# The last ten of sixteen experts: activation read from PSUM, its minimum moved into DVE's product, the up half clipped by DVE instead of GpSimd

## The edit

For experts 6 to 15 (DIRECT = 6) ScalarE no longer runs the gate's Relu: the activation reads the gate bank in PSUM, with scale and bias, and writes glu. The limit of the gate is applied behind it, as a minimum with GLU_TOP inside DVE's product (AC.e). The clip of the up half for these experts (MN.e) is a DVE instruction, which also takes off LIMIT + 1. PE waits for the activation instead of the Relu before it overwrites a gate bank. All four lists have new orders, over the whole kernel; shown are the ends of the lists.

```diff
@@ -34,6 +34,7 @@
 ALPHA, LIMIT = 1.702, 7.0
+GLU_TOP = float(np.float32(LIMIT / (1.0 + np.exp(-ALPHA * LIMIT))))
...
 TENSOR_ORDER = 
...
-bi.3 D.0 G.5 D.1 G.6 D.2 U.6 D.3 U.7 G.7 G.8 D.4 U.8 G.9 D.5 U.9 G.10 U.10 D.6 D.7 U.11 D.8 G.11 U.12 G.12 D.9 U.13 D.10 G.13
-U.14 D.11 G.14 D.12 U.15 G.15 D.13 D.14 D.15
+x2.3 rT.0 lg.3 U.0.2 G.0.2 U.1.2 bi.0 G.1.2 U.2.2 U.3.2 rT.1 U.4 rT.2 idle.4.2 U.5 bi.1 G.2.2 idle.4.4 rT.3 bi.2 bi.3 D.0 G.3.2
+G.4 D.1 G.5 D.2 U.6 D.3 U.7 G.6 G.7 D.4 U.8 U.9 G.8 U.10 D.5 U.11 D.6 G.9 G.10 U.12 D.7 U.13 G.11 D.8 D.9 G.12 U.14 G.13 U.15
+G.14 D.10 D.11 G.15 D.12 D.13 D.14 D.15
...
 SCALAR_ORDER = 
...
-RG.1.2 RG.2.2 lexp.3 rT.0 rT.1 GL.0 rT.2 rT.3 GL.1 RG.3.2 GL.2 RG.4 GL.3 RU.4 GL.4 RG.5 RU.5 RG.6 GL.5 RU.6 RG.7 RU.7 GL.6 RU.8
-RG.8 GL.7 GL.8 RG.9 RU.9 GL.9 RG.10 RU.10 RU.11 GL.10 RG.11 GL.11 RG.12 GL.12 RU.12 RU.13 RG.13 RU.14 GL.13 RG.14 GL.14 RU.15
-RG.15 GL.15
+RU.3.2 rT.1 GL.0 RG.1.2 rT.2 rT.3 GL.1 RG.2.2 GL.2 RG.3.2 GL.3 RG.4 RU.4 RU.5 GL.4 RG.5 RU.6 RU.7 GL.5 GL.6 RU.8 GL.7 RU.9 GL.8
+RU.10 RU.11 GL.9 GL.10 RU.12 RU.13 GL.11 GL.12 RU.14 RU.15 GL.13 GL.14 GL.15
...
 VECTOR_ORDER = 
...
-M.5.2 M.5.3 cut.5 M.6.0 M.6.1 cut.6 M.7.0 on.0 M.7.1 cut.7 lo.0 x1.0 on.1 x2n.0 lo.1 x1.1 on.2 x2n.1 lo.2 lo.3 lo.4 x1.2 on.3
-x2n.2 lg.0 x1.3 lo.5 x2n.3 lg.1 cs.0 x2l.3 cs.1 rt.0 lg.2 lg.3 rt.1 cs.2 cs.3 rt.2 bi.0 rt.3 bi.1 AC.0 bi.2 AC.1 bi.3 AC.2 AD.0
-AC.3 AD.1 AD.2 AC.4 AD.3 lo.6 AC.5 AD.4 AC.6 AD.5 AC.7 lo.7 AC.8 AD.6 AD.7 AC.9 AC.10 AD.8 AD.9 AC.11 AD.10 AC.12 AD.11 AC.13
-AD.12 AC.14 AD.13 AC.15 AD.14 AD.15
+M.2.7 M.3.0 M.3.1 M.3.2 wm M.3.3 M.3.4 M.3.5 wtop wsq cut.2 wsc M.3.6 M.3.7 M.4.0 M.4.1 cut.3 M.4.2 lo.0 M.4.3 M.5.0 M.5.1 M.5.2
+cut.4 M.5.3 lo.1 cut.5 M.6.0 M.6.1 cut.6 lo.2 M.7.0 lo.3 on.0 M.7.1 cut.7 x1.0 on.1 x2n.0 x1.1 on.2 x2n.1 lo.4 x1.2 lg.0 x2n.2
+cs.0 on.3 lo.5 lo.6 x1.3 rt.0 lg.1 x2n.3 lg.2 cs.1 x2l.3 cs.2 lg.3 rt.1 bi.0 rt.2 lo.7 cs.3 rt.3 bi.1 AC.0 bi.2 bi.3 AC.1 AD.0
+AC.2 AD.1 AC.3 AD.2 AC.4 AD.3 MN.6 AC.5 AD.4 AC.6 MN.7 MN.8 AC.7 AC.8 MN.9 AD.5 MN.10 AD.6 MN.11 AC.9 MN.12 AD.7 AC.10 AD.8
+AC.11 AD.9 AC.12 MN.13 MN.14 AD.10 AC.13 AD.11 MN.15 AC.14 AD.12 AC.15 AD.13 AD.14 AD.15
...
 POOL_ORDER = 
...
-rs.3 MN.0 MN.1 MN.2 MN.3 hi.6 MN.4 MN.5 hi.7 MN.6 MN.7 MN.8 MN.9 MN.10 MN.11 MN.12 MN.13 MN.14 MN.15
+hi.5 hi.6 sel.2.0.0 sel.2.0.1 sel.2.1.0 sel.2.1.1 rs.0 sel.3.0.0 sel.3.0.1 sel.3.1.0 rs.1 sel.3.1.1 pad x2l.0 x2l.1 rs.2 x2l.2
+hi.7 rs.3 MN.0 MN.1 MN.2 MN.3 MN.4 MN.5
...
@@ -161,7 +161,7 @@
 
 
 
-SPLIT = 4
+SPLIT, DIRECT = 4, 6
 PART_TILES = ((0, 1), (2,), (3,))
 PARTS = [(e, part) for part in range(len(PART_TILES)) for e in range(SPLIT)]
 TOKENS = {None: slice(0, S)}
@@ -316,8 +316,8 @@
             sem(n) for n in ("root_done", "inv_done", "scale_done", "low_w", "biases"))
         high_w = [sem(f"high_w{c}") for c in range(E // 2)]
 
-        gate_mm, up_mm, relu_done, low_done, clip_done, glu_done, act_done, down_mm, acc_done, y_rdy, out_done = (
-            sem(n) for n in ("gate_mm", "up_mm", "relu_done", "low_done", "clip_done", "glu_done", "act_done", "down_mm", "acc_done",
+        gate_mm, up_mm, relu_done, low_done, clip_done, late_clip, glu_done, act_done, down_mm, acc_done, y_rdy, out_done = (
+            sem(n) for n in ("gate_mm", "up_mm", "relu_done", "low_done", "clip_done", "late_clip", "glu_done", "act_done", "down_mm", "acc_done",
                              "y_rdy", "out_done"))
 
         def cols(i):
@@ -662,7 +662,9 @@
                 if e % 2 == 0:
                     pe.wait_ge(low_w, e // 2 + 1)
                 await_inputs(e, part)
-                if last_of_bank(e, part):
+                if e >= DIRECT + 2:
+                    pe.wait_ge(glu_done, e - 1)
+                elif last_of_bank(e, part):
                     pe.wait_ge(relu_done, last_of_bank(e, part))
                 first_products(e, 0, ps_s[:, e % 2, :], TOKENS[part]).then_inc(gate_mm, 1)
 
@@ -800,9 +802,15 @@
                 act.first(a.activation(low[:, e % RING, at], ps_s[:, 2 + e % 2, at], ACT.Relu, bias=up_b[:, e:e + 1], scale=w_neg[:])).then_inc(low_done, 1)
 
             def gated(e):
-                act.wait_ge(relu_done, turns(e))
-                act.wait_ge(const_rdy, 6)
-                act.first(a.activation(glu[:, e % RING], glu[:, e % RING], ACT.Gelu_apprx_sigmoid, bias=limit[:], scale=-1.0)).then_inc(glu_done, 1)
+                if e < DIRECT:
+                    act.wait_ge(relu_done, turns(e))
+                    act.wait_ge(const_rdy, 6)
+                    act.first(a.activation(glu[:, e % RING], glu[:, e % RING], ACT.Gelu_apprx_sigmoid, bias=limit[:], scale=-1.0)).then_inc(glu_done, 1)
+                    return
+                act.wait_ge(gate_mm, turns(e))
+                act.wait_ge(act_done, e - RING + 1)
+                act.first(a.activation(glu[:, e % RING], ps_s[:, e % 2, :], ACT.Gelu_apprx_sigmoid, bias=gub_s[:, e, 0:1],
+                             scale=w_pos[:])).then_inc(glu_done, 1)
 
             stages = {"xc": tokens, "q0": first_query_part, "q1": second_query_part, "k0": first_key_part, "k1": second_key_part,
                       "vv": token_values, "Kl": low_keys, "pr": pair,
@@ -1010,14 +1018,26 @@
                 dve.alone()
                 dve.first(v.tensor_tensor(acc[:, t, :], x1[:, t, :], x_bank[t % 2][:, 0:D], ALU.subtract)).then_inc(x_read[t % 2], 1)
 
+            def clip(e):
+
+                dve.wait_ge(low_done, turns(e))
+                dve.first(v.tensor_scalar(low[:, e % RING], low[:, e % RING], 2 * LIMIT, LIMIT + 1.0, ALU.min, ALU.subtract)).then_inc(late_clip, 1)
+
             def gated(e):
 
                 dve.wait_ge(glu_done, e + 1)
-                dve.wait_ge(clip_done, e + 1)
+                if e < DIRECT:
+                    dve.wait_ge(clip_done, e + 1)
+                else:
+                    dve.wait_ge(late_clip, e - DIRECT + 1)
                 if e >= RING:
                     dve.wait_ge(down_mm, e - RING + 1)
-                dve.first(v.scalar_tensor_tensor(out=acts[:, e % RING], in0=low[:, e % RING], scalar=LIMIT + 1.0, in1=glu[:, e % RING],
-                                       op0=ALU.subtract, op1=ALU.mult)).then_inc(act_done, 1)
+                if e < DIRECT:
+                    dve.first(v.scalar_tensor_tensor(out=acts[:, e % RING], in0=low[:, e % RING], scalar=LIMIT + 1.0, in1=glu[:, e % RING],
+                                           op0=ALU.subtract, op1=ALU.mult)).then_inc(act_done, 1)
+                else:
+                    dve.first(v.scalar_tensor_tensor(out=acts[:, e % RING], in0=glu[:, e % RING], scalar=GLU_TOP, in1=low[:, e % RING],
+                                           op0=ALU.min, op1=ALU.mult)).then_inc(act_done, 1)
 
             def add_expert(e):
                 dve.wait_ge(down_mm, e + 1)
@@ -1039,7 +1059,7 @@
                       "ql": query_left, "q2": third_query_part, "kc": key_products, "ka": key_sum, "kl": key_left, "k2": third_key_part,
                       "Kh": high_keys, "x2l": low_inputs, "wm": weights_largest, "wtop": weights_top, "wsq": weights_square, "wsc": weights_scale, "lo": low_weights,
                       "M": maximum, "cut": cut_maxima, "on": heads,
-                      "x1": residual, "x2n": normal, "lg": logits, "cs": choose, "rt": routes, "bi": bias, "AC": gated, "AD": add_expert}
+                      "x1": residual, "x2n": normal, "lg": logits, "cs": choose, "rt": routes, "bi": bias, "MN": clip, "AC": gated, "AD": add_expert}
             for job in VECTOR_ORDER:
                 stage, index = parts(job)
                 stages[stage](*index)
```

More of the change, by code:

```diff
@@ L63 @@
 TENSOR_ORDER = """
[L64 to L71, removed]
@@ L72 @@
-U.1.0 oT.3 U.2.0 G.1.0 lg.0 onT.3 G.2.0 x2.2 y.3 G.3.0 U.3.0 U.0.1 G.0.1 lg.2 G.1.1 U.1.1 lg.1 idle.4.5 x2.3 idle.4.2 U.2.1
-U.3.1 G.2.1 U.0.2 lg.3 G.3.1 G.0.2 U.1.2 idle.4.4 rT.0 U.2.2 G.1.2 U.3.2 G.2.2 U.4 rT.1 U.5 bi.0 bi.1 G.3.2 rT.2 G.4 rT.3 bi.2
-bi.3 D.0 G.5 D.1 G.6 D.2 U.6 D.3 U.7 G.7 G.8 D.4 U.8 G.9 D.5 U.9 G.10 U.10 D.6 D.7 U.11 D.8 G.11 U.12 G.12 D.9 U.13 D.10 G.13
-U.14 D.11 G.14 D.12 U.15 G.15 D.13 D.14 D.15
+idle.0.2 xt.B idle.0.7 q.B xt.A r.B k v q.A r.A idle.0.3 idle.0.6 K.0 pr.B.0 idle.0.2 pr.B.1 K.1 idle.0.1 M.0.0 M.0.1 pr.B.2
@@ new lines @@
+M.0.2 M.0.3 pr.B.3 pr.B.4 M.0.4 pr.B.5 pr.B.6 M.0.5 pr.B.7 pr.A.0 M.0.6 M.0.7 pr.A.1 M.1.0 pr.A.2 pr.A.3 pr.A.4 M.1.1 M.1.2
+pr.A.5 T.0 M.1.3 pr.A.6 M.1.4 pr.A.7 M.1.5 M.1.6 S.0.3.0 S.0.3.1 M.1.7 S.0.0.0 M.2.0 S.0.0.1 M.2.1 S.0.1.0 M.2.2 S.0.1.1 M.2.3
+T.1 S.0.2.0 M.2.4 S.0.2.1 M.2.5 gr.0 gr.1 S.1.3.0 M.2.6 M.2.7 gr.2 M.3.0 M.3.1 S.1.3.1 S.1.0.0 M.3.2 gr.3 S.1.0.1 M.3.3 S.1.1.0
+M.3.4 flip M.3.5 M.3.6 S.1.1.1 S.1.2.0 M.3.7 S.1.2.1 M.4.0 spread V.0.0 T.2 V.0.1 S.2.2.0 S.2.2.1 M.4.1 M.4.2 S.2.0.0 S.2.0.1
@@ new lines @@
+V.0.2 T.3 M.4.3 S.2.1.0 S.2.1.1 M.5.0 M.5.1 S.3.2.0 M.5.2 S.3.2.1 S.3.0.0 M.5.3 M.6.0 S.3.0.1 S.3.1.0 M.6.1 T.4 V.0.3 T.5 M.7.0
```

(34 more changed lines are left out.)

## The program it belongs to

```python
logits = x @ router_w + router_b
topv, topi = jax.lax.top_k(logits, 4)
topw = softmax(topv)                     # scattered to scores[t, e]
gu = einsum('th,ehf->tef', x, gate_up_proj) + gate_up_bias
gate = minimum(gu[..., ::2], 7.0)
up = clip(gu[..., 1::2], -7.0, 7.0)
glu = gate * sigmoid(gate * 1.702)
act = (up + 1.0) * glu
out = einsum('te,teh->th', scores, einsum('tei,eih->teh', act, down_proj) + down_bias)
```

## Baseline

| | before |
|---|---|
| time, median of 3 | 111.35 us |
| the profiled execution's own time | 111.44 us |
| its span, slowest core (all cores 109.1 to 109.9) | 109.9 us |
| PE busy / PE weight loads | 100.7 us (92%) / 64.2 us (58%) |
| DVE busy | 88.9 us (81%) |
| ScalarE busy | 80.5 us (73%) |
| GpSimd busy | 61.6 us (56%) |
| chain that ended last, by engine | PE 82%, DVE 5%, DMA 4%, ScalarE 3% |
| GpSimd clip (MN), 16 times | 26.9 us, 1.68 us each |
| ScalarE gated activation (GL), 16 times | 11.3 us, 0.71 us each |
| granted TensorE clock of the cores | 0.991 to 1.000 |

### Its profile

The page is one execution under the profiler, slowest core; times in us unless marked ns, Lnnn a source line. Parts: engine busy times, 40 slices in busy tenths (PEclk is TensorE's granted clock), DMA queues, the critical chain, the costliest instruction groups (busy, mean ns, idle before and its releaser), DMA issues.

```text
span 109.9 us, 2296 instructions; the slowest of 8 cores (109.1 to 109.9 us)
## 1 busy us (share of the span) xinstructions
PE 100.7 (92%) x782; PEld 64.2 (58%) x782; DVE 88.9 (81%) x264; ACT 80.5 (73%) x165; POOL 61.6 (56%) x72
## 2 busy tenths in 40 slices
PE   4959989999999999999999998999999999999840
PEld 1425857864773556544444866746776685766730
DVE  0367999999968695938869877888999879999880
ACT  4011577678973789999992899998998998998700
POOL 6942000004020496998476923599499999978600
PEclk9999999999999999999999999999999999999999
DMA  1789998700000000000000000000000000000003
GB/s 48 82 255 322 368 286 267 303 21 3 6 0 0 0 0 6 0 3 0 0 0 0 6 0 0 3 0 6 0 0 0 0 0 6 3 0 3 0 0 96
DMA packets 2748, 5.74 MB, mean 52 GB/s; under 512 B 672, under 2 KB 2096, under 8 KB 2480
## 3 DMA queue, kind: packets, MB, share of 16 engines
q1 hardware_dynamic: 2736, 5.60, 17.4%
HBM read 5.33 MB, written 0.26 MB: 51 GB/s over the span
## 4 chain that ended last, share of the span: by engine, by line
PE 82%; DVE 5%; DMA 4%; ACT 3%; issue 2%; POOL 0%; SPq 0%; DVEq 0%; ACTq 0%
PE ps_s L636 19%; PE ps_o L568 9%; PE ps_s L554 8%; PE ps_m L689 7%; PE ps_m L528 5%; PE ps_s L507 4%; DMA X<-x 4%; PE ps_x L689 4%; PE ps_s L528 3%; PE ps_m L526 2%; PE ps_o L689 2%; PE ps_o L644 2%; PE ps_x L540 2%; PE ps_x L621 2%; PE ps_s L526 1%
## 5 line engine op out<-in xcount | busy, mean ns | idle before, releaser
L426 POOL TENSOR_SCALAR low<-low 128x512 f32<-128x512 f32 x16 | 26.9, 1679 | 7.0 <-ACT low L800 6.1
L756 ACT ACTIVATE probs<-ps_s 128x512 f32<-128x512 f32 x40 | 21.6, 601 | 1.6 <-PE ps_s L554 1.2
L411 POOL TENSOR_SCALAR_AFFINE_SELECT probs<-probs 128x512 f32<-128x512 f32 x16 | 10.4, 662 | 21.4 <-ACT probs L756 21.3
L636 PE MATMUL ps_s<-x2hl,gu_hi 128*128 128x512 f16 (+2 forms) x96 | 20.9, 308 | 0.5 <-ACT low L800 0.3
L939 DVE TENSOR_REDUCE negmax<-ps_m 128x1 f32<-128x512 f32 (+3 forms) x30 | 18.0, 634 | 2.9 <-PE ps_m L528 2.8
L791 ACT ACTIVATE glu<-ps_s,gate_b,w_neg 128x512 f32<-128x512 f32 (+2 forms) x24 | 15.1, 635 | 1.1 <-PE ps_s L636 1.0
L800 ACT ACTIVATE low<-ps_s,up_b,w_neg 128x512 f32<-128x512 f32 (+2 forms) x24 | 14.8, 636 | 0.7 <-PE ps_s L636 0.5
L636 PE MATMUL ps_s<-x2hl,gu_lo 128*128 128x512 f16 (+2 forms) x48 | 14.5, 308 | 0.0
L401 POOL TENSOR_SCALAR gu_hi<-gu_s,w_scale 128x512 f16<-128x512 f32 x8 | 12.9, 1620 | 1.8 <-DVE w_scale L924 1.6
L554 PE MATMUL ps_s<-Qs,Ks 128*128 128x512 bf16 x40 | 13.6, 380 | 0.0
L1019 DVE SCALAR_TENSOR_TENSOR acts<-low,glu 128x512 f32<-128x512 f32 x16 | 11.7, 733 | 1.5 <-POOL low L426 0.9
(11 more groups left out here) (174 smaller groups left out, 188.6 us busy)
## 6 DMA issues: line engine op xcount, KB each, us to landing
gu_s<-gate_up SPq DMA_DIRECT2D x1, 2048.0 KB, 15.3
dn_s<-down SPq DMA_DIRECT2D x1, 1024.0 KB, 15.6
selq_s<-sel_q SPq DMA_DIRECT2D x1, 768.0 KB, 8.6
con<-consts SPq DMA_DIRECT2D x1, 384.5 KB, 6.0
X<-x SPq DMA_DIRECT2D x2, 128.0 KB, 3.4
con_a<-consts_a SPq DMA_DIRECT2D x1, 256.0 KB, 6.8
out<-y_out SPq DMA_DIRECT2D x4, 64.0 KB, 1.6
selk_s<-sel_k SPq DMA_DIRECT2D x1, 192.0 KB, 6.7
```

Source lines behind the costliest of these rows:

```text
L426: pool.first(g.tensor_scalar(low[:, e % RING], low[:, e % RING], 2 * LIMIT, None, ALU.min)).then_inc(clip_done, 1)
L636: last = pe.first(mm(bank[:, at], w[:, e, which, :], x2hl[:, xp, at], start=(k == 0), stop=(k == 2)))
L756: act.first(a.activation(probs[:, slot(t, j), kk, half, :], ps_s[:, s % SCORE_BANKS, :], ACT.Exp)).then_inc(exp_done, 1)
```

## Forecast, written ahead of the run

It took PE and DVE, busy 25.1 and 25.4 of the last 27.3 us, as the bound. The tail gains 1.2 us at best, DVE's added clips take back about a third: 0.9 us gained, 110.5 us, range 109.8 to 112.0.

## On the chip

Slower: a run takes 4.5% more time than it did.

The changed kernel takes 116.22 us (median of 4, 116.02 to 116.49) against 111.37 us: it is slower by 4.9 us. The ratio is 1.045, with a 95% interval of 1.043 to 1.048.

A forecast was written before the change was run, and what follows sets the result against it.

The forecast's parts named there:

- What ScalarE and GpSimd lose is off the path while PE runs: Experts stage: ten ScalarE gate passes and ten GpSimd clips of 1.7 us removed gain time only at the tail.
- The sum: DVE's work in the stage, from 80 us on: 25.4 - 1.8 + 3.4 = 27.0 us, less about 0.7 overlap, ending at 106.3 to 106.8.
- "milder" way to the other side: Before the stage: earlier low-weight passes delay the maxima or the router, costing half a microsecond; slower overall had chance 0.24.
- A clip costs nearer 0.34 than 0.69 us: Each clip on DVE costs nearer the 0.34 us SBUF pass than the 0.69 us PSUM pass.
- DVE takes back about a third of the gain: End of the stage: DVE, not PE, ends at 106.3 to 106.8 us, leaving 0.9 of at best 1.2 us gained.
- strongest way to the other side: In the stage: clips cost 0.6 to 0.7 us, DVE needs about 30, PE waits, kernel about 113; slower overall had chance 0.24.
- Without the wait of 0.94 us before the last down product the end moves to 106.1 at best: Tail: PE's wait for DVE's last activation product goes, additions follow closer; end moves from 107.3 us, gaining 1.2 at best.

## Review

### Why the prediction was wrong

It gave 110.5 us, a gain of 0.9 us; the kernel takes 116.2 us, outside its range, and slower where faster was the likelier case.

The main cause of the outcome is TensorE's granted clock. On the slowest core PE ran at the 1.2 GHz level for 6.8 us, from 71.0 to 77.9 us, and the part of the kernel that holds this stretch took 2.72 us more than on a core whose clock held. Just before it fell, PE had waited four times for 1.08 us in all, and was busy for 1.92 of 3 us; before the change, at the same place, for 2.71. With six zero products (matmuls whose result nothing reads) added in these waits, and nothing taken away, no core lost the clock ahead of the tail and the kernel took 113.55 us, 2.7 us less. When the six that the new order has behind 72 us were moved there instead, a new wait of 0.57 us arose where they had stood, and five of eight cores ran at half clock for 3.4 us behind it (115.06 us). The Trainium skill, page "TensorE: Matmul & The Clock Gate", section "A second HAM failure mode: psum-queue depth-cycling", has a kernel in which short waits of PE between groups of matmuls make the clock go back and forth; this trace agrees in that no wait from 68 to 71 us is longer than 0.49 us, but here the clock falls once and comes back once ahead of the tail.

Point by point:

- "What ScalarE and GpSimd lose is off the path while PE runs" held. ScalarE lost 5.7 us and GpSimd 17.1 us of work, and no run shows a gain of more than 0.25 us from it: that is what the new instructions gave in the old orders with clips of 32 of the 512 columns (the others left unclipped), 0.21 us each on DVE (111.19 us).
- The sum began at the stage, and took everything ahead of it as unchanged, but for a "milder" way to the other side, low weights that delay the maxima or the router, worth half a microsecond. This is the step that failed. The diff gives all four engines new orders over the whole kernel, and the stage of the experts begins 1.0 us later (61.6 us instead of 60.6, mean of the cores), with a new wait of 1.06 us at 45 us where DVE makes low weights ahead of the maxima that PE wants. This much is the milder way, at about its price: with these two jobs exchanged the stage begins 0.65 us earlier, four of eight cores run at half clock for 3.4 us and none for 6.8, and the kernel took 114.14 us. That the same orders leave PE thin from 68 to 71 us, and that this costs the clock, 2.7 us, was not among the ways named.
- "A clip costs nearer 0.34 than 0.69 us" held: 0.41 us, with the next instruction 0.34 us behind it, or 0.46 where that instruction needs the clip's result. The Trainium skill, page "VectorE: DVE Perf Modes", section "Mode 2×_2P — use both read ports for one tensor", lets a tensor_scalar in fp32 between SBUF tiles do two elements a cycle; the trace agrees, 512 columns from SBUF taking 0.41 us and from PSUM 0.69.
- "DVE takes back about a third of the gain" was mis-sized. The sum gave DVE 27.0 us of work from 80 us on (3.4 us of clips in, 1.8 us of weights out), took 0.7 us off for overlap, and counted no idle time. (With 0.9 us gained of a possible 1.2, DVE takes back a quarter, not a third.) The work was right: on a core with full clock DVE is busy for 26.9 us from 80 us on. But it ends at 109.0 us, with 2.1 us of waiting in between, 0.99 us of it for a down product at 100 us, and what stands behind it in DVE's list starts later for it. The new instructions put into the old orders, where the weights stay in the stage, took 113.51 us, 2.1 us more than before; with the clips cut to 32 columns 2.3 us of this went. So in the old orders the clips on DVE bring the kernel to where the forecast's strongest way to the other side had it, about 113 us, though a clip has the cheap price.
- "Without the wait of 0.94 us before the last down product the end moves to 106.1 at best" did not come about: PE waits 0.62 and 0.50 us for DVE at the last two down products on a core with full clock. Which side of the change this is due to is not settled. With the orders new up to the first down product and the old instructions and orders behind it (and the zero products added) the waits are 0.74 and 0.94 us, and the kernel takes 114.03 us, 0.5 us more than with the new ones there.

Of the 4.9 us, then, 2.7 are the clock and 2.1 are waits. On a core with full clock these are 0.9 us ahead of the first product of the stage and 1.0 us from there to the stores. Of the 1.0 us, PE's longer waits up to 71 us (1.08 instead of 0.44 us), ahead of any changed instruction, make 0.64, and those at the last down products 0.18. What stays open is what sets the waits at the end, DVE's load or the order, and why the run with the gap at 45 us closed lost the clock for half as long (3.4 instead of 6.8 us).

### What to carry to other kernels

A diff that gives an engine a new order over the whole kernel changes the whole kernel: look for a producer that now stands behind an unrelated job just ahead of what another engine waits for, and count PE's busy time in the stretches that are already thin, as a few short waits there can cost more than their own length in clock (here four of 1.08 us in all, and 2.7 us). Work moved off an engine that nobody waits for onto one that is 93% busy can be paid for almost in full, even where each piece is cheap (2.3 us of kernel time for the 2.5 us between whole and small clips). Zero products that filled waits of PE kept the clock here and cost no time; where PE has work they cost their own (0.6 us for six in the kernel before), so add before you move.

### What the runs showed of the hardware

- The clock is lost by each core for itself, and not in each execution by the same: with the same program and the same waits within 0.1 us of each other, core 7 kept it, core 0 ran at half clock for 3.4 us and core 2 for 6.8 us. The metric, the slowest of eight cores, takes the worst of the draws: 113.55 us with the clock held, 116.22 us with it lost.
- PE's busy time just before does not tell alone whether the clock falls. It was busy for 1.99 of 3 us on core 7 of the changed kernel, and for 2.42 of 3 us on core 4 of the kernel before with its zero products late, and both kept the clock; with the zero products moved back, core 0 was busy for 2.42 of 3 us and lost it.
- An fp32 tensor_scalar of DVE between SBUF tiles takes 0.41 us for 512 columns and 0.17 us for 32, so about 0.5 ns a column; a following instruction that reads its result starts 0.46 us after its start, one that does not after 0.34 us.
